# A first pass that splits and transposes an adjacency matrix: ScalarE's magnitudes spread over the steps, small work moved to GpSimd, x loaded first

**Profiler page.** One profiled execution on the slowest core, in us unless ns is written; L12 is line 12 of the kernel. 1 busy time (PEld: TensorE's weight loads), 2 busy tenths in 40 slices (PEclk: granted clock), 3 DMA queues, 4 the chain that ended last, 5 costly groups with the idle time before them and its releaser, 6 DMA issues.

```text
span 2185.5 us, 33758 instructions
## 1 busy us (share of the span) xinstructions
PE 2121.7 (97%) x13556; PEld 1186.1 (54%) x13556; DVE 1162.7 (53%) x2412; ACT 480.1 (22%) x874; POOL 47.6 (2%) x114
## 2 busy tenths in 40 slices
PE   5899999999999999999999999999999999999998
PEld 4777888875444444544444444454454444444444
DVE  6887777764434433433553684475353353344356
ACT  7887777632101101200210110010000000000000
POOL 0000000000000000100000000000000000000000
PEclk9999999999999999999999999999999999999999
DMA  9999989893663564577256366547636745646693
GB/s 333 351 324 310 292 287 279 261 326 120 245 251 132 193 240 184 180 258 260 82 220 234 153 219 244 211 158 270 260 121 224 263 164 215 257 183 232 250 369 133
DMA packets 114169, 507.58 MB, mean 232 GB/s; under 512 B 12768, under 2 KB 18272, under 8 KB 70112
## 3 DMA queue, kind: packets, MB, share of 16 engines
q1 hardware_dynamic: 112096, 499.14, 63.5%
q0 software_dynamic: 1920, 6.29, 0.9%
HBM read 434.08 MB, written 71.30 MB: 231 GB/s over the span
## 4 chain that ended last, share of the span: by engine, by line
PE 86%; DVE 8%; ACT 3%; issue 2%; ACTq 0%; POOL 0%; DVEq 0%; POOLq 0%
PE bank L1008 26%; PE bank L1009 26%; PE bank L1010 26%; ACT ysum L563 2%; PE bank L1019 2%; DVE blocks L735 2%; DVE blocks L729 2%; PE bank L1089 2%; PE bank L1080 2%; PE bank L1104 2%; ACT blocks L595 1%; PE bank L1137 1%; DVE y_part L769 0%; DVE y_part L758 0%; PE bank L1135 0%
## 5 line engine op out<-in xcount | busy, mean ns | idle before, releaser
L1008 PE MATMUL bank<-blocks,x_parts 128*128 128x512 f16 (+1 forms) x3836 | 1181.3, 323 | 40.8 <-DVE blocks L735 40.5
L1009 PE MATMUL bank<-blocks,x_parts 128*128 128x512 f16 (+1 forms) x3836 | 1180.4, 322 | 0.0
L1010 PE MATMUL bank<-blocks,x_parts 128*128 128x512 f16 (+1 forms) x3836 | 1179.7, 322 | 0.0
L769 DVE SCALAR_TENSOR_TENSOR y_part<-bank,x_undo,y_part 128x512 f32<-128x512 f32 x545 | 408.4, 749 | 720.8 <-PE bank L1010 720.8
L1008 PEld LDWEIGHTS bank<-blocks,x_parts 128*128 128x128 f16 x3836 | 375.6, 98 | 350.9 <-DVE blocks L735 48.7
L1009 PEld LDWEIGHTS bank<-blocks,x_parts 128*128 128x128 f16 x3836 | 375.8, 98 | 297.3 <-issue 21.9
L1010 PEld LDWEIGHTS bank<-blocks,x_parts 128*128 128x128 f16 x3836 | 375.8, 98 | 292.1
L649 ACT ACTIVATE x_parts<-x_f,x_scale 128x512 f16<-128x512 f32 x80 | 57.7, 722 | 663.1 <-DVE x_scale L712 663.1
L735 DVE TENSOR_TENSOR blocks<-bank,blocks 128x512 f16<-128x512 f32 x256 | 171.9, 685 | 52.0 <-ACT blocks L595 51.4
L1019 PE MATMUL bank<-ident,blocks 128*128 128x128 f32 x1024 | 157.0, 277 | 14.3 <-DVE blocks L729 14.3
L595 ACT ACTIVATE blocks<-bank 128x512 f16<-128x512 f32 x256 | 150.6, 595 | 66.2 <-PE bank L1019 63.9
(11 more groups left out here) (86 smaller groups left out, 778.6 us busy)
## 6 DMA issues: line engine op xcount, KB each, us to landing
blocks<-adjT SPq DMA_DIRECT2D x343, 1024.0 KB, 4.8
blocks<-adj SPq DMA_DIRECT2D x128, 512.0 KB, 6.0
adjT<-blocks SPq DMA_DIRECT2D x256, 256.0 KB, 5.1
x_f<-x POOLq DMA_DIRECT2D x16, 256.0 KB, 5.2
x<-x_f POOLq DMA_DIRECT2D x8, 256.0 KB, 3.9
result<-x_f SPq DMA_DIRECT2D x8, 256.0 KB, 4.6
mat<-mats SPq DMA_DIRECT2D x1, 704.0 KB, 12.7
vec<-rowvecs SPq DMA_DIRECT2D x1, 256.0 KB, 5.5
```

The costliest lines, as they stand in the source:

```text
L769: nc.vector.scalar_tensor_tensor(y_part[:, i, :], src, x_undo[:, s % 2, c:c + 1], y_part[:, i, :], ALU.mult, ALU.add).then_inc(s_evict, 1)
L1008: nc.tensor.matmul(to, x_parts[:, s % 2, k, 0, :], head, start=start, stop=False)
L1009: nc.tensor.matmul(to, x_parts[:, s % 2, k, 0, :], tail, start=False, stop=False)
L1010: return nc.tensor.matmul(to, x_parts[:, s % 2, k, 1, :], head, start=False, stop=stop)
```

**Old kernel.**

- time, median of 3: 2187.06 us (2186.3 to 2187.22)
- the profiled execution: 2187.28 us, span 2185.5 us
- granted TensorE clock, mean: 0.999
- TensorE matmul busy: 2121.7 us (97%)
- VectorE busy: 1162.7 us (53%)
- ScalarE busy: 480.1 us (22%)
- GpSimd busy: 47.6 us (2%)
- DMA: 507.58 MB, mean 232 GB/s

**Reference program.**

```python
for _ in range(3):
    v = mlp(adj @ u, uv_W1, uv_b1, ...)      # three 128x128 layers, leaky relu
    u = mlp(adj @ v, vu_W1, vu_b1, ...)
x = layernorm(x + v)
Ap = alpha * adj, with (1 - alpha) added on the diagonal
x = layernorm(x + relu((Ap / Ap.sum(axis=1)) @ x @ W.T + b))
x = layernorm(x + x @ W_self.T + (adj @ x) @ W_neigh.T + b)
h = relu(adj @ (f1[:, None] * (adj @ (x @ W1))))
x = layernorm(x + adj @ (f2[:, None] * (adj @ (h @ W2))))
```

**Patch.**

- The x loads are issued ahead of row 0 of `adj`.
- The magnitudes of a row are begun half a row earlier: two of its parts in steps 4 and 6 of the row but one before it, two in steps 0 and 2 of the row before it; until now they stood in steps 0 to 3 of the row before. ScalarE's scaling of the next row moves from step 6 to step 7.
- The row factor diagonals (128 x 128) and the eight first x heads (128 x 512) are made by GpSimd, until now by ScalarE. GpSimd's reductions for the first chunks are woven between the diagonals.
- VectorE makes x's scale and the first x tail before it makes row 0's scale, until now after.

```diff
--- before.py
+++ after.py
@@ -487,11 +487,9 @@
                     wait_block_stored(sp, i, c)
                 sp.dma_start(slot_flat[b], adjT[i, c]).then_inc(s_slot[b], 16)
 
-            for h in range(PARTS):
-                load_nat(0, h)
             for i in range(2):
                 sp.dma_start(x_f32[:, x_half(i), :], x_v[:, x_half(i), :]).then_inc(s_x[i], 16)
-            for t in range(1, NATS):
+            for t in range(NATS):
                 for h in range(PARTS):
                     load_nat(t, h)
             sp.dma_start(mat[:, :, :], mats.rearrange("m p f -> p m f")).then_inc(s_w, 16)
@@ -533,10 +531,27 @@
                 pool.wait_ge(s_pmax, n)
                 nc.gpsimd.partition_all_reduce(all_max[:, :], part_max[:, :], P, AMAX).then_inc(s_amax, 1)
 
+            def diagonal(t):
+                i, j = divmod(t, ROWS)
+                pool.wait_ge(s_rundo, t + 1)
+                if j == 0 and i:
+                    pool.wait_ge(s_bcast, i)
+                nc.gpsimd.tensor_scalar(diag[:, j, :], ident[:, :], row_undo[:, j:j + 1], None,
+                                        ALU.mult).then_inc(s_diag, 1)
+
             reduce_max(1)
+            pool.wait_ge(s_xscale, 1)
+            for q in range(CHUNKS):
+                nc.gpsimd.tensor_scalar(x_parts[:, 0, rows(q), 0, :], x_f32[:, rows(q), :], x_scale[:, 0, 0:1], None,
+                                        ALU.mult).then_inc(s_xhead, 1)
+            for t in range(TILES):
+                diagonal(t)
+                if t >= ROWS and t % ROWS == 2:
+                    reduce_max(t // ROWS + 1)
             for f in range(CHUNKS * LAST):
                 s, i = f // CHUNKS, chunk_of(f)
-                reduce_max(f + 2)
+                if f >= CHUNKS - 1:
+                    reduce_max(f + 2)
                 if STAGES[s] == "conv2":
 
                     pool.wait_ge(s_new, done(f))
@@ -572,14 +587,6 @@
                 nc.scalar.activation(nat_part(t, h), nat_part(t, h), ACT.Copy, scale=row_scale[:, j:j + 1],
                                      accum_out=part_row_sum[:, j, h:h + 1]).then_inc(s_ascaled, 1)
 
-            def diagonal(t):
-                i, j = divmod(t, ROWS)
-                act.wait_ge(s_rundo, t + 1)
-                if j == 0 and i:
-                    act.wait_ge(s_bcast, i)
-                nc.scalar.activation(diag[:, j, :], ident[:, :], ACT.Copy,
-                                     scale=row_undo[:, j:j + 1]).then_inc(s_diag, 1)
-
             def heads(t, q):
                 i, j = divmod(t, ROWS)
                 act.wait_ge(s_turned, CHUNKS * t + q + 1)
@@ -652,23 +659,19 @@
             for h in range(PARTS):
                 row_magnitudes(0, h)
             scale_part(0)
-            act.wait_ge(s_const, 1)
-            diagonal(0)
+            for h in range(PARTS // 2):
+                row_magnitudes(1, h)
             for t in range(TILES):
                 i, j = divmod(t, ROWS)
                 for q in range(CHUNKS):
-                    if t == 0:
-                        act.wait_ge(s_xscale, 1)
-                        nc.scalar.activation(x_parts[:, 0, rows(q), 0, :], x_f32[:, rows(q), :], ACT.Copy,
-                                             scale=x_scale[:, 0, 0:1]).then_inc(s_xhead, 1)
                     heads(t, q)
                     if t + 1 < TILES:
-                        if q < PARTS:
-                            row_magnitudes(t + 1, q)
-                        if q == 6:
+                        if q in (0, 2):
+                            row_magnitudes(t + 1, 2 + q // 2)
+                        if q == 7:
                             scale_part(t + 1)
-                        if q == 7:
-                            diagonal(t + 1)
+                    if t + 2 < TILES and q in (4, 6):
+                        row_magnitudes(t + 2, q // 2 - 2)
                     if i and (j, q) == (0, 4):
                         if i == 1:
                             act.wait_ge(s_w, 16 * 5)
@@ -679,7 +682,7 @@
                         layer3(i - 1)
                     if i and (j, q) == (1, 7):
                         x_head(i - 1)
-                    if (j, q) == (3, 4):
+                    if (j, q) == (3, 5):
                         act.wait_ge(s_bcast, i + 1)
                         nc.scalar.activation(undo_row[:, i, :], m1[:, :], ACT.Copy).then_inc(s_undo, 1)
 
@@ -898,10 +901,6 @@
                                                x_scale[:, s % 2, i:i + 1], x_parts[:, s % 2, rows(i), 0, :],
                                                ALU.mult, ALU.subtract).then_inc(s_xtail, 1)
 
-            dve.wait_ge(s_const, 1)
-            row_scales(0)
-            scale_part(0, 0)
-            scale_part(0, 1)
             for i in range(2):
                 dve.wait_ge(s_x[i], 16)
                 nc.vector.tensor_reduce(half_max[:, i:i + 1], x_f32[:, x_half(i), :], axis=AX.XY, op=ALU.max,
@@ -913,16 +912,23 @@
                          s_xexp, s_xundo, s_xscale, 1)
             dve.wait_ge(s_xscale, 1)
 
+            def first_x_tail(q):
+                dve.wait_ge(s_xhead, q + 1)
+                nc.vector.scalar_tensor_tensor(x_parts[:, 0, rows(q), 1, :], x_f32[:, rows(q), :],
+                                               x_scale[:, 0, 0:1], x_parts[:, 0, rows(q), 0, :],
+                                               ALU.mult, ALU.subtract).then_inc(s_xtail, 1)
+
+            first_x_tail(0)
+            row_scales(0)
+            scale_part(0, 0)
+            scale_part(0, 1)
             for t in range(TILES):
                 i, j = divmod(t, ROWS)
                 for q in range(CHUNKS):
                     if i and (j, q) == (0, 0):
                         z_of_first(i - 1)
-                    if t == 0:
-                        dve.wait_ge(s_xhead, q + 1)
-                        nc.vector.scalar_tensor_tensor(x_parts[:, 0, rows(q), 1, :], x_f32[:, rows(q), :],
-                                                       x_scale[:, 0, 0:1], x_parts[:, 0, rows(q), 0, :],
-                                                       ALU.mult, ALU.subtract).then_inc(s_xtail, 1)
+                    if t == 0 and q:
+                        first_x_tail(q)
                     tails(t, q)
                     if q == 0:
                         scale_part(t, 2)
```

**Outcome.** Slower: a run takes 1.2% more time than it did.

The changed kernel takes 2213.68 us (median of four, 2210.1 to 2214.22) against 2187.14 us: 1.0117 times as long, 95% interval 1.0104 to 1.0130. It is 26.5 us slower, where 17 us faster was forecast. The profiled execution has a span of 2212.4 us, and a granted TensorE clock of 0.994 on average.

The account below looks back on a forecast made before the run. No single engine was taken as full in the first pass; only TensorE's 34 us idle and the 23.7 us before its first product could be won. 13 us steady, 3 at the start and 1 in row 0: 2187 to 2170 us, range 2158 to 2185.

Parts of the forecast that it names:

- a small gain for ScalarE: First pass: the diagonals leave ScalarE too, but are small; no separate size was given.
- 3 us earlier: Start: the first product, at 23.74 us before, was estimated to come 3 us earlier with x loaded first.
- not 6: Start: x's scale no longer waits behind the row's scaling, so the reduction at 20.41 us runs some 6 us earlier.
- the sum: Whole kernel: 13 us of steady idle, 3 us at the first product and 1 us in row 0 make 17 us.
- The 13 us for spreading the magnitudes: First pass, 23.7 to 470 us: under half of TensorE's idle is won, 1, 3, 4 and 5 us by stretch.
- 5 us for the time from 233 to 470 us: Last stretch of the first pass: 5 us won of TensorE's 11.8 us idle.
- The way to the other side: Rival: slow GpSimd heads and reduction, VectorE's first x tail holding row scaling, DMA absorbing the gain; 2192 us, slower 0.07.

**Why the prediction was wrong.**

The main cause: GpSimd was given work of a second kind, and at each change between its reduction across partitions and an elementwise instruction it does nothing for 6.7 to 9.3 us (6.4 to 10.1 us over all runs), whatever the work: after a 128x1 multiply of 0.27 us the gap was 7.25 us. Seven such changes stood just ahead of a reduction that VectorE waits for, and cost 24.1 of the 26.5 us; the first x heads on GpSimd cost 8.8 to 9.6 us more at the start, and the rest of the change won 5.8. The kernel before went from elementwise work to the reduction once, at the start, where the gap was nearly hidden behind VectorE; the changed kernel does so once per chunk besides, with the way back as often. The trace records a pair of MODIFY_POOL_CONFIG instructions at the start of each of these gaps. On this the Trainium skill, "GPSIMD Engine Reference", section "Instruction dispatch", says that the first call to freshly loaded code pays a load of about 6 us that no instruction of the profile shows; the trace agrees on the kind of gap, but here it is longer, 6.4 to 10.1 us, and it is paid at every change.

- The diagonals were called a small gain for ScalarE, and no price was put on where they go. This step failed. The diagonal that GpSimd made just ahead of a chunk's reduction held that reduction 5.29 us past its input in the first of seven chunks, and with it x's scale, VectorE and TensorE. With the reduction moved one diagonal ahead, and all else kept, the kernel took 2189.55 us instead of 2213.68: 24.1 us (23.6 if each is set against the kernel before as timed beside it). The kernel before with seven 128x1 multiplies at the same places took 2206.05 us instead of 2186.58: 19.5 us.
- The first product was to come 3 us earlier and came 12.0 us later (35.72 against 23.74 us). The reduction of x's maximum did come earlier, by 2.8 us and not 6: its input came 6.4 us earlier, at 13.47 us, but GpSimd's first change ended only at 17.64. Then the change to the x heads took 8.8 us more (18.61 to 27.39 us), and the changed order on VectorE put row 0's scaling behind the first x tail, so all of it waited. With heads and diagonals back on ScalarE the kernel took 2180.78 us, with the diagonals alone back 2190.37: the first x heads on GpSimd cost 9.6 us. Even so the forecast's 3 us were lost: without any new work on GpSimd the first product came 2.5 us later than before, since with x loaded first the magnitudes of row 0 began at 12.23 us instead of 4.68 and its scaling at 21.05 us instead of 12.82. The later loading of row 0 had no term in the sum.
- The 13 us for spreading the magnitudes were right in sign and too large. From chunk to chunk (times between GpSimd's reductions, in the traces) the kernel with heads and diagonals on ScalarE is ahead of the kernel before by 1.9, 1.5 and 1.5 us in the first three and by 0.4, 0.4 and 0.3 in the next three; with 3.1 us from the first product to the first of these reductions that makes 9.1 us, of which 2.5 us are given back at the start (6.6 us between the two traces' spans, 5.8 us between the medians). The forecast had 5 us for the time from 233 to 470 us; the last three of these intervals, from 251 to 430 us, gave 1.1. The idle time of TensorE ended with VectorE's tails in both kernels: its short waits for them went from 33.8 to 28.6 us. Why no more was won isn't shown: VectorE waited for ScalarE's heads in its turn, 45.5 us between 60 and 460 us in the kernel before and 51.6 us in that run, so unloading ScalarE alone did not end the waits.
- The way to the other side was half seen. The prediction's rival had GpSimd hold VectorE's first tail by being slow at the heads, for 2192 us. It was slow (12.38 us for eight, 1.55 us each, against 0.72 on ScalarE), but only the first one is waited for; the change of kind ahead of it, 8.8 us, was the larger part, and the seven stalls weren't foreseen.

The sum, from the runs: 24.1 us for the seven stalls, 8.8 us for the x heads on GpSimd (2189.55 less 2180.78, the diagonals being worth nothing measurable either way), and -5.8 us for the rest make 27.1 us, against 26.5 measured. These are steps from one median to the next, so that they add up proves nothing; the 0.6 us between the two totals is the difference of the kernel before's two medians, 2187.14 and 2186.58.

What stays open: how much of the rest comes from the spread magnitudes and how much from x loaded first and VectorE's new order; no run took these apart.

**What to carry to other kernels.**

Before work goes to an engine that looks idle, ask what kind of instruction it runs now: a second kind between two reductions on GpSimd cost 6.4 to 10.1 us per change in these runs, however small the work. A change of kind that can't be avoided cost nothing measurable where it lay just behind the last result that someone waited for, so that the engine stood ready before its next input came: one moved line was worth 24 us. And of an idle time that several engines share, waiting for each other in turn, only part is won by unloading one of them: of 13 us forecast here, at most 9.1 came.

**What the runs showed of the hardware.**

- An idle stretch "issue" on GpSimd isn't a wait for anything in the program: it was 6.7 to 8.4 us between a diagonal and a reduction, and 9.3 us between the first reduction and the first x head. A pair of MODIFY_POOL_CONFIG instructions stands at its start, 0.2 us after the end of the diagonal. It starts when the instruction before it ends, not when the input comes: the input of the reduction at 107.05 us came 1.9 us into the gap, and the gap still ended 7.24 us after the diagonal.
- After the stall TensorE was not at full speed. It had been busy for 2.7 us of the 6.5 us from 101 to 107.5; the granted clock of the next 3.5 us was 0.69 of full, so part of them passed at 1.2 GHz and part at 2.4. From 108.70 to 112.15 us it was 0.52, nearly all at 1.2 GHz, while TensorE was busy for 3.35 of the 3.45 us: a loss of at most 1.7 us by my estimate (3.45 us at 0.52 of the speed), on top of the wait. All seven stalls show it: the clock is 0.84 to 0.88 in the 11 to 13 us around each. Four transposes took 1.06 us there and 0.62 us from 112.19 on:

```profile
110.06 1.06 PE L1025 MATMUL bank<-ident,blocks 128*128 128x128 f32 x4
...
112.19 0.62 PE L1025 MATMUL bank<-ident,blocks 128*128 128x128 f32 x4
```

- While GpSimd made the x heads, three of VectorE's x tails, which read two tiles of SBUF, took 1.02 to 1.20 us instead of 0.75; its scalings, with one input tile, stayed at 1.27 to 1.28 us. The Trainium skill, "GPSIMD Engine Reference", section "Specifications", says that GpSimd shares its SBUF interfaces with VectorE and that they contend where VectorE has two SBUF inputs; the trace agrees.
